# Two graph convolutions: gathering by TensorE from a table in two four-byte parts instead of three two-byte parts

### What does this kernel compute?

```python
def gcn_conv(x, edge_index, W, b):
    """PyG GCNConv: out = D^{-1/2} (A+I) D^{-1/2} (x W) + b."""
    n = x.shape[0]
    loop = jnp.arange(n)
    row = jnp.concatenate([edge_index[0], loop])
    col = jnp.concatenate([edge_index[1], loop])
    deg = jnp.zeros((n,), dtype=x.dtype).at[col].add(1.0)
    deg_inv_sqrt = jnp.where(deg > 0, jax.lax.rsqrt(deg), 0.0)
    norm = deg_inv_sqrt[row] * deg_inv_sqrt[col]
    h = x @ W
    msg = h[row] * norm[:, None]
    out = jax.ops.segment_sum(msg, col, num_segments=n)
    return out + b
h = gcn_conv(x, edge_index, W1, b1)
h = gcn_conv(h, edge_index, W2, b2)
return jax.nn.leaky_relu(h, negative_slope=0.1)
```

### Which lines change?

The table is split into two parts of type float32r (four bytes) in place of three of bf16, so a picking step has two products in place of three; each product is now done for two halves of 512 edges, as one picked unit is eight tiles (two groups) wide. 15 such units are picked in each convolution: 30 groups, 120 tiles; 178 groups are gathered. A mask is 128 x 1024 of four bytes, and five are in rotation, where there were sixteen of 128 x 512 of two bytes. The step count falls from 1029 to 735 per convolution. `code`, the input of the masks, has one buffer in place of two; `pX`, the PSUM result of the picks, holds one unit at a time, so the first step of a unit waits for the copy-out of the unit before. The steps of a unit are spread over its own stretch of gathered groups. The copy-out stands ahead of the one-hots of its group on ScalarE, and no longer behind them. Cut to its core:

```diff
@@ -1103,14 +1104,21 @@
             NG = T // G
-            XG = 21
+            XG, XH = 15, 2
             FROM, REST = 2, 8
-            NF = NG - XG
-            XS, MASKS, AHEAD = XG * NB, 16, 2
-            X0 = NF * G * P
+            NF = NG - XG * XH
+            XS, MASKS, AHEAD = XG * NB, 5, 2
+            X0, XW = NF * G * P, XH * G * P
+
+            def first_of(k):
+                return FROM + k * (NF - FROM - REST) // XG
             def steps_until(g):
-                return max(0, min(XS, -(-(g + 1 - FROM) * XS // (NF - FROM - REST))))
+                k = max((k for k in range(XG) if first_of(k) <= g), default=None)
+                if k is None:
+                    return 0
+                of, to = first_of(k), first_of(k + 1)
+                return k * NB + min(NB, -(-(g + 1 - of) * NB // (to - of)))
@@ -1119,7 +1127,7 @@
                 order.append(("f", g))
-                order += [("x", k) for k in range(XG) if whole[k] + 5 == g]
+                order += [("x", XH * k + j) for k in range(XG) for j in range(XH) if whole[k] + 5 + 2 * j == g]
             assert len(order) == NG
@@ -1132,16 +1140,15 @@
                 rows_x = sb(L + "rows_x", [P, 2, G, F], fp32, cx)
-                turned = sb(L + "turned", [P, G * P], fp32, cx)
-                part = sb(L + "part", [P, 3, NB, F], bf16, cx)
-                rest = sb(L + "rest", [P, GB, F], fp32, cx)
-                mask = sb(L + "mask", [P, MASKS, G * P], bf16, cx)
-                lo = sb(L + "lo", [P, G * P], bf16, cx)
-                hi1 = sb(L + "hi1", [P, G * P], bf16, cx)
-                code = sb(L + "code", [P, 2, G * P], bf16, cx)
+                turned = sb(L + "turned", [P, XH, G * P], fp32, cx)
+                part = sb(L + "part", [P, 2, NB, F], f32r, cx)
+                mask = sb(L + "mask", [P, MASKS, XW], f32r, cx)
+                lo = sb(L + "lo", [P, XW], bf16, cx)
+                hi1 = sb(L + "hi1", [P, XW], bf16, cx)
+                code = sb(L + "code", [P, XW], bf16, cx)
                 p_of = sb(L + "p_of", [P, 1], fp32, cx)
                 pA = ps(cx, L + "pA", [P, HOTS, G, P])
-                pX = ps(cx, L + "pX", [P, 2, G * P])
+                pX = ps(cx, L + "pX", [P, XH, G * P])
                 pT = ps(cx, L + "pT", [P, G, P])
@@ -1168,8 +1173,8 @@
                             for to, of in ((lo, src_lo), (hi1, src_hi)):
-                                sp.dma_start(to[:], bass.AP(tensor=of.tensor, offset=X0 + k * G * P,
-                                                            ap=[[0, P], [1, G * P]])).then_inc(s_lines, 16)
+                                sp.dma_start(to[:], bass.AP(tensor=of.tensor, offset=X0 + k * XW,
+                                                            ap=[[0, P], [1, XW]])).then_inc(s_lines, 16)
@@ -1191,9 +1196,10 @@
                             ae.wait_ge(s_pick, (k + 1) * NB)
-                            if k >= 1:
-                                ae.wait_ge(s_turn, k)
-                            nc.scalar.activation(turned[:], pX[:, k % 2, :], ACT.Copy).then_inc(s_taken, 1)
+                            for j in range(XH):
+                                if k >= 1:
+                                    ae.wait_ge(s_turn, XH * (k - 1) + j + 1)
+                                nc.scalar.activation(turned[:, j, :], pX[:, j, :], ACT.Copy).then_inc(s_taken, 1)
@@ -1220,13 +1226,13 @@
                             nc.scalar.activation(part[:, 0, i * GB:(i + 1) * GB, :], of, ACT.Copy).then_inc(s_first, 1)
-                            ae.wait_ge(s_rest, i + 1)
-                            nc.scalar.activation(part[:, 1, i * GB:(i + 1) * GB, :], rest[:], ACT.Copy).then_inc(s_second, 1)
                             kind, g = order[q]
+                            if kind == "f" and g in whole:
+                                take(whole.index(g))
                             if q < GROUPS:
@@ -1234,8 +1240,6 @@
                                     take_turned(k)
-                            if kind == "f" and g in whole:
-                                take(whole.index(g))
@@ -1243,30 +1247,33 @@
                             if k == 0 and h % GB == 0:
-                                pe.wait_ge(s_third, h // GB + 1)
-                            if h == 0 and k >= 2:
-                                pe.wait_ge(s_taken, k - 1)
+                                pe.wait_ge(s_second, h // GB + 1)
+                            if h == 0 and k >= 1:
+                                pe.wait_ge(s_taken, XH * k)
                             pe.wait_ge(s_mask, step + 1)
-                            for i in range(3):
-                                last = nc.tensor.matmul(pX[:, k % 2, :], part[:, i, h, :], mask[:, step % MASKS, :],
-                                                        start=h == 0 and i == 0, stop=h == NB - 1 and i == 2)
+                            for i in range(2):
+                                for j in range(XH):
+                                    last = nc.tensor.matmul(pX[:, j, :], part[:, i, h, :],
+                                                            mask[:, step % MASKS, j * G * P:(j + 1) * G * P],
+                                                            start=h == 0 and i == 0, stop=h == NB - 1 and i == 1)
                             last.then_inc(s_pick, 1)
-                        def turn(k):
-
-                            pe.wait_ge(s_taken, k + 1)
-                            if k >= 1:
-                                pe.wait_ge(s_x, k)
+                        def turn(n):
+
+                            pe.wait_ge(s_taken, n + 1)
+                            if n >= 1:
+                                pe.wait_ge(s_x, n)
                             for u in range(G):
-                                last = nc.tensor.transpose(pT[:, u, :], turned[:, u * P:(u + 1) * P], ident[:])
+                                last = nc.tensor.transpose(pT[:, u, :], turned[:, n % XH, u * P:(u + 1) * P], ident[:])
                             last.then_inc(s_turn, 1)
                                     pick(step)
-                                if g - 3 in whole:
-                                    turn(whole.index(g - 3))
+                                for j in range(XH):
+                                    if g - 3 - 2 * j in whole:
+                                        turn(XH * whole.index(g - 3 - 2 * j) + j)
                             pe.wait_ge(s_hot, q + 1)
@@ -1288,27 +1295,23 @@
                                 dve.wait_ge(s_lines, 32 * (k + 1))
-                                if k >= 2:
-                                    dve.wait_ge(s_mask, (k - 1) * NB)
-                                nc.vector.scalar_tensor_tensor(code[:, k % 2, :], lo[:], p_of[:], hi1[:], ALU.is_equal,
+                                if k >= 1:
+                                    dve.wait_ge(s_mask, k * NB)
+                                nc.vector.scalar_tensor_tensor(code[:], lo[:], p_of[:], hi1[:], ALU.is_equal,
                                                                ALU.mult).then_inc(s_code, 1)
                                 dve.wait_ge(s_pick, step - MASKS + 1)
-                            nc.vector.tensor_scalar(mask[:, step % MASKS, :], code[:, k % 2, :], float(h + 1), None,
+                            nc.vector.tensor_scalar(mask[:, step % MASKS, :], code[:], float(h + 1), None,
                                                     ALU.is_equal).then_inc(s_mask, 1)
                             dve.wait_ge(s_first, i + 1)
-                            if i >= 1:
-                                dve.wait_ge(s_third, i)
-                            nc.vector.tensor_tensor(rest[:], of, part[:, 0, i * GB:(i + 1) * GB, :], ALU.subtract
-                                                    ).then_inc(s_rest, 1)
-                            dve.wait_ge(s_second, i + 1)
-                            nc.vector.tensor_tensor(part[:, 2, i * GB:(i + 1) * GB, :], rest[:],
-                                                    part[:, 1, i * GB:(i + 1) * GB, :], ALU.subtract).then_inc(s_third, 1)
+                            nc.vector.tensor_tensor(part[:, 1, i * GB:(i + 1) * GB, :], of,
+                                                    part[:, 0, i * GB:(i + 1) * GB, :].bitcast(fp32), ALU.subtract
+                                                    ).then_inc(s_second, 1)
```

More of the change, by code:

```diff
@@ L22 @@
 bf16 = mybir.dt.bfloat16
+f32r = mybir.dt.float32r
 i32 = mybir.dt.int32
@@ L1158, in convolve @@
                 s_first = sem(cx, L + "s_first")
-                s_rest = sem(cx, L + "s_rest")
                 s_second = sem(cx, L + "s_second")
-                s_third = sem(cx, L + "s_third")
                 with nc.Block() as block:
```

### What did one profiled run look like?

The page is one execution under the profiler, slowest core; times in us unless marked ns, Lnnn a source line. Parts: engine busy times, 40 slices in busy tenths (PEclk is TensorE's granted clock), DMA queues, the critical chain, the costliest instruction groups (busy, mean ns, idle before and its releaser), DMA issues. The chain is left out here.

```text
span 6033.6 us, 105723 instructions
## 1 busy us (share of the span) xinstructions
PE 4662.4 (77%) x30297; PEld 3566.1 (59%) x30552; DVE 3587.4 (59%) x13035; ACT 4060.0 (67%) x7861; POOL 4243.3 (70%) x4275
## 2 busy tenths in 40 slices
PE   5666666559999999787899999699999845555555
PEld 3665666537888888676455555555555534444544
DVE  5777778763334334898544544454444456766676
ACT  3888888757777777897544444444444448888885
POOL 2777777547777777556677777777777757777775
PEclk9888888875555555899899999799999965555556
DMA  4444444215555555674222222222222223333332
GB/s 147 133 133 133 133 134 133 73 44 155 153 156 154 153 156 153 198 219 146 60 60 58 60 58 59 60 57 60 59 60 60 55 65 83 83 83 84 83 82 62
DMA packets 407383, 617.80 MB, mean 102 GB/s; under 512 B 85884, under 2 KB 261478, under 8 KB 406710
## 3 DMA queue, kind: packets, MB, share of 16 engines
q0 software_dynamic: 154368, 345.37, 21.9%
q1 hardware_dynamic: 251318, 263.64, 15.6%
q10 hardware_dynamic: 1152, 2.01, 0.1%
HBM read 531.00 MB, written 79.70 MB: 101 GB/s over the span
## 5 line engine op out<-in xcount | busy, mean ns | idle before, releaser
L1185 POOL DMA_INDIRECT sum_rows<-tab_row,src_idx x1496 | 1447.3, 967 | 496.6 <-issue 453.2
L1251 PE MATMUL sum_pX<-sum_mask,sum_part 128*128 128x512 bf16 x5988 | 1370.3, 380 | 9.4 <-issue 0.7
L1212 ACT ACTIVATE sum_hot<-iota,local 128x128 f32<-128x128 f32 x1664 | 530.7, 389 | 872.5 <-PE sum_pA L1280 864.5
L1333 DVE TENSOR_TENSOR acc<-acc,sum_pA 128x128 f32 x1664 | 474.1, 285 | 954.8 <-PE sum_pA L1280 927.0
L616 POOL DMA_INDIRECT l_rows<-tab_qv,src_idx x832 | 791.4, 951 | 349.4 <-issue 248.0
L348 POOL DMA_INDIRECT l_rows<-tab_ax,src_idx x832 | 818.5, 984 | 280.2 <-issue 253.2
L1251 PEld LDWEIGHTS sum_pX<-sum_mask,sum_part 128*128 128x128 bf16 x6174 | 606.9, 98 | 654.4 <-issue 8.6
L616 POOL DMA_INDIRECT l_rows<-tab_wh,src_idx x832 | 787.2, 946 | 258.1 <-issue 252.3
L659 PE MATMUL l_pA<-l_hotA,l_wrow 128*128 128x128 f32 x3328 | 649.9, 358 | 99.4 <-ACT l_hotA L705 50.9
L701 ACT ACTIVATE l_hotA<-iota,local 128x128 f32<-128x128 f32 x1664 | 525.8, 386 | 201.6 <-PE l_pA L659 201.5
L659 PEld LDWEIGHTS l_pA<-l_hotA,l_wrow 128*128 128x128 f32 x3328 | 575.3, 261 | 117.8 <-ACT l_hotA L705 104.0
(11 more groups left out here) (295 smaller groups left out, 9286.6 us busy)
## 6 DMA issues: line engine op xcount, KB each, us to landing
l_line<-dst_at SPq DMA_DIRECT2D x312, 256.0 KB, 3.5
spill<-l_rows SPq DMA_DIRECT2D x104, 512.0 KB
sum_rows<-spill SPq DMA_DIRECT2D x104, 512.0 KB
sum_line<-src_lo SPq DMA_DIRECT2D x104, 256.0 KB
sum_rows<-tab_row,src_idx POOLq DMA_INDIRECT x1496
l_rows<-tab_qv,src_idx POOLq DMA_INDIRECT x832
l_rows<-tab_ax,src_idx POOLq DMA_INDIRECT x832
l_rows<-tab_wh,src_idx POOLq DMA_INDIRECT x832
```

Of the source, the lines that this page charges most:

```text
L1185: nc.gpsimd.indirect_dma_start(rows[:, g % R, u, :], None, tab_row, bass.IndirectOffsetOnAxis(src_idx[:, t:t + 1], 0)).then_inc(s_rows[g % ...
L1212: last = nc.scalar.activation(hot[:, q % HOTS, u, :], iota[:], ACT.Square, scale=-1.0, bias=local[:, t:t + 1])
L1251: last = nc.tensor.matmul(pX[:, k % 2, :], part[:, i, h, :], mask[:, step % MASKS, :], start=h == 0 and i == 0, stop=h == NB - 1 and i == 2)
L1333: nc.vector.tensor_tensor(acc[:, bass.ds(at, P)], acc[:, bass.ds(at, P)], pA[:, q % HOTS, u, :], ALU.add).then_inc(s_add, 1)
```

### How long did it take before?

| | |
|---|---|
| time, median of 3 runs (range) | 6033.79 us (6033.3 to 6039.5) |
| span of the profiled execution | 6033.6 us |
| TensorE matmul busy over the span | 4662.4 us (77%) |
| VectorE, ScalarE, GpSimd busy | 3587.4, 4060.0, 4243.3 us |
| indirect gathers of both convolutions (line 1185) | 1496, 967 ns each |
| picking matmuls of both convolutions (line 1251) | 5988 records, 1370.3 us busy |
| masks of both convolutions (line 1298) | 2058, 588.1 us busy |

### What did the forecast say?

With GpSimd's floor at 896 us, TensorE was to bound each convolution: about 905 us plus 15 us of stops, 920 against 950. That is 60 us less in all, giving 5973 us, range 5935 to 6250.

### What happened to the run time?

The kernel now needs 2.9% more time.

The kernel became slower: 6213.05 us (6203.7 to 6214.5) against 6034.42 us in the same runs, a ratio of 1.0289 with a 95% interval of 1.0276 to 1.0302. The profiled execution's span is 6201.7 us, against 6033.6 before.

A forecast was written before the change was run, and what follows sets the result against it.

The forecast's parts named there:

- GpSimd's floor: Gathers in each convolution: 36 fewer, at 1.258 us each with issuing, bring GpSimd's least time from 941 to 896 us.
- TensorE's 920 us: Each convolution after the change: about 905 us for fifteen units and the ends, plus 15 us of stops, against 950 before.
- GpSimd sets the pace and TensorE stands close behind: Convolutions before the change: gathers take 941 of 950 us; TensorE is 97% busy and waits 11 us in 400.
- VectorE can keep up: VectorE's masks: at two elements per cycle about 0.69 us each, so 50 us per unit, which fits.
- The strongest way to slower: VectorE's masks at one element per cycle: 1.2 us each, 76 us per unit, kernel about 6450 us; slower overall had chance 0.30.
- A four-byte pick passes once, at 0.221 us: TensorE's picks: 512 columns in one pass at the old pace; 2940 picks replace 3087, 32 us less.
- One unit with its groups holds TensorE for 59 us: TensorE per unit: 43 us of picks plus 16 us of sums and turns, against 56 us of gathers.
- 1 us of stop at each unit's start: TensorE at unit starts: single result and code buffers stop it an estimated 1 us, 15 us together per convolution.
- 60 us off in all: Both convolutions together: 30 us less in each, 920 against 950 us.

### Why was the prediction wrong?

5973 us was forecast, in a range of 5935 to 6250, with 62% for faster; measured were 6213 us, 2.9% slower. The direction and the reason for it were wrong. That the time lies inside the range is luck, as the way to slower that the forecast named was another.

The step that failed is GpSimd's floor: that 36 gathers fewer bring it from 941 to 896 us per convolution, with a gather still at 1.258 us including its issuing, so that TensorE's 920 us decide. A gather took 1.465 us in mid-convolution, and the gathers' spans came to 1036 and 1031 us. The main cause is that the new mask, one VectorE instruction of 697 ns at two elements per cycle, stops GpSimd's issuing of gathers while it runs: a gather's mean rose from 967 to 1147 ns. With the masks cut to one column and all else kept (TensorE then picks by stale masks), gathers took 953 ns and the kernel 5930.6 us; with TensorE's picks nearly removed and the masks kept, gathers stayed at 1121 ns and the kernel took 6167 us. So the masks do it and not the picks. With each mask made in two instructions of 512 columns, gathers took 1017 ns and the kernel 6017.9 us, 0.3% faster than before: with the same bytes and more mask time, the shorter instructions alone gave back 195 of the 6213 us. Masks made at one element per cycle by instructions of 683 ns, with VectorE 98% busy, left the gathers at 957 ns; so length alone does not do it, and the pace of two elements per cycle and the length count together. The one-element form is also another operation, with an operand in PSUM; which of these differences frees GpSimd was not separated.

Point by point:

- GpSimd sets the pace and TensorE stands close behind: right for the kernel before. After the change TensorE was to decide; GpSimd still did, and waited only 1.5 us of 400 for TensorE.
- VectorE can keep up, since a four-byte mask of 1024 runs at two elements per cycle in 0.69 us: right, 0.697 us. The forecast judged VectorE by its own time alone and took the mode as the good case. The strongest way to slower named there, one element per cycle with VectorE as the pace, did not come about; forced in a run, it gave 6374 us, not 6450.
- A four-byte pick passes once, at 0.221 us: one pass is right, the pace nearly so. By the same measure (busy time over count, full clock, nothing holding TensorE up) it is 329.8/1363 = 0.242 us, with the weight load at 188 ns where the two-byte one took 98. In the kernel after, at a granted clock of 0.97 to 0.98, it was 293.5/1183 = 0.248 us.
- One unit with its groups holds TensorE for 59 us: about right. With the masks cut to one column, 1363 picks in 400 us make 57.5 us for a unit's 196, sums and turns among them. The slower pick was made up by a term that was too large: busy times of groups overlap (329.8 for picks, 94.7 for sums and 7.8 for turns make 432 us in a window of 400), so adding them counted some time twice.
- 1 us of stop at each unit's start, 15 us per convolution: too much as far as it shows. With one-column masks TensorE waited 7.4 us in both convolutions together for the copies out of the single result buffer.
- 60 us off in all: the room was there, and more. With one-column masks, which also take away most of VectorE's mask time, the same schedule came out 107 us under the kernel before.

There was a trace of it in the profile before: gathers took 954 ns in mid-convolution, and the 35 after the last mask of the second one 944 ns. Of the 317 that began between 4000 and 4400 us 38 took more than 0.97 us, and 36 of these end 0.80 to 0.85 us after the end of a mask (24 of the 279 others do). The fixed gather time was taken from a stretch with short masks and carried to one with long ones.

### What carries over to other kernels?

When GpSimd issues DMAs on the path that sets the end, a VectorE instruction has a second price beside its own time: for as long as it runs at two or more elements per cycle it can stop an issue. Before widening such an instruction or its type, compare the length of gathers in stretches with and without it, and look whether gathers end at a fixed distance behind its ends; then keep each one short, or use a form that runs at one element per cycle if VectorE has the time. And busy times of groups on TensorE overlap: take a pace from counts per window rather than from a sum of groups.

### What did the hardware show that was not expected?

- The hold-up goes by the mode and the length of a mask instruction, not by the share of time that masks take. Mean gather in mid-convolution: 0.954 us with two-byte masks of 0.308 us (VectorE 33% of the time in masks), 1.020 us with four-byte half masks of 0.460 us (69%), 1.165 us with masks of 0.699 us (52%), 0.957 us with one-element masks (86%). Gathers longer than 0.97 us that end 0.10 to 0.15 us after a mask, so held shortly before their end, are none of 317 with two-byte masks, 22 of 302 with half masks and 126 of 272 with full masks. Why the two-byte masks, which by their time run at more than two elements per cycle, held so little was not tried: their length and their type were not separated.
- The hold-up goes both ways. Half masks took 0.42 us in the middle, but 138 of the 666 that began between 4000 and 4400 us took more than 0.5 us, and all 138 end 0.24 to 0.26 us after the end of a gather (of the 528 others 16 end 0.2 to 0.3 us after one). Before the change 76 of 459 two-byte masks took more than 0.33 us, where the middle one took 0.285 us, and 72 of the 76 end 0.10 to 0.15 us after a gather. So a mask that comes upon a gather near its end waits for it. A gather does not hold VectorE for its whole 0.94 us: 129 half masks that ran inside one, at least 0.15 us from its start and its end, took 0.41 to 0.43 us. By the Trainium skill, page "SBUF — State Buffer", section "Who interferes with whom", whichever of the two engines comes second waits when VectorE is in a two-port mode, and the first has the ports for its whole instruction. Both kinds of wait agree with the first half of that; the 129 masks inside a gather do not agree with the second.
- With most of its picks gone TensorE was granted 0.54 to 0.57 of its 2.4 GHz, near 1.2 GHz, and a matmul of the sums took 416 ns where it had taken 284; as gathers set the pace, it cost nothing that shows.
